# Layer 3 feed-forward: tiles of two 64-row parts, each with its own expert, and two sums in DRAM

## The diff under test

Tiles now hold two parts of 64 rows, and each part has an expert of its own: 48 parts in 24 tiles, all run. The second part's expert is loaded whole for every tile by SyncE into a ring of three buffers. The first part uses the same buffer where its expert is the second part's, the previous buffer where its expert is that of the tile before, and else one of two spare buffers that GpSimd fills by indirect DMAs; these are issued for every tile, and their row numbers lie out of bounds where no load is needed. TensorE reads the place of the first part's weights from a table into a register. Every gate, up and down product becomes two products of 64 output rows. The last of the three inner blocks of down is loaded and multiplied with 128 rows (zeros behind row 96), so down takes 768 KB. Since one tile may now hold a token twice, each part adds into its own DRAM sum; both are read back, turned and added. Weights lie in DRAM as whole rows per partition in place of 512-wide slabs. In layer 0, VectorE's tables change, and a loop over head pairs is written out.

```diff
-    NAMES, TILES, PLACES = 4, 31, 32
+    NAMES, TILES, PLACES = 4, 24, 24
+    PART, PARTS = 64, 48
     INNER = 352
     WIDE = 2 * INNER
-    BUFFERS, ROWS = 4, 3
+    DOWN_AT, ROW = KD * WIDE, KD * WIDE + 3 * D
+    RING, SPARE, ROWS = 3, 2, 3
     INNER_TILES = [(0, P), (P, 2 * P), (2 * P, INNER)]
...
-        self.gate_up = c.sb(own, n + "_gate_up", [P, self.BUFFERS, KD * self.WIDE])
-        self.down = c.sb(own, n + "_down", [P, self.BUFFERS, 3, D])
+        self.weights = c.sb(own, n + "_weights", [P, self.RING + self.SPARE, self.ROW])
+        self.sums = self.weights[:, 0, 0:2 * self.groups * D].rearrange("p (x g d) -> p x g d", x=2, g=self.groups)
...
+    def load_ring(self, c, sp, t):
+
+        q = t % self.RING
+        at = sp.value_load(self.ring_rows[0:1, t:t + 1], min_val=0, max_val=P * (self.experts - 1))
+        wait(sp, self.s("gate_up_units"), t - self.RING + 2 if t >= self.RING else 0)
+        sp.dma_start(self.weights[:, q, 0:self.DOWN_AT],
+                     c.a["l3f_gate_up"][bass.DynSlice(at, P), :]).then_inc(self.s(f"gate_up_landed{q}"), 16)
+        wait(sp, self.s("d_units"), t - self.RING + 2 if t >= self.RING else 0)
+        sp.dma_start(self.weights[:, q, self.DOWN_AT:self.ROW],
+                     c.a["l3f_down"][bass.DynSlice(at, P), :]).then_inc(self.s(f"down_landed{q}"), 16)
+
+    def load_spare(self, c, pool, t, part):
+
+        q, (name, a, z) = t % self.SPARE, (("gate_up", 0, self.DOWN_AT), ("down", self.DOWN_AT, self.ROW))[part]
+        wait(pool, self.s("d_units" if part else "gate_up_units"), t - self.SPARE + 1)
+        pool.indirect_dma_start(self.weights[:, self.RING + q, a:z], None, c.a["l3f_" + name],
+                                bass.IndirectOffsetOnAxis(self.spare_rows[:, t:t + 1], 0),
+                                bounds_check=self.experts * P - 1, oob_is_err=False).then_inc(
+                                    self.s(f"spare_{name}_landed{q}"), 16)
...
+        for t in range(self.RING, self.TILES):
+            self.load_ring(c, sp, t)
+        sp.wait_ge(self.s("d_units"), self.TILES)
+        for x in range(2):
+            sp.wait_ge(self.s(f"added_up{x}"), 16 * self.TILES)
+            sp.dma_start(self.sums[:, x, :, :], self.sum_drams[x][0:self.tokens, :].rearrange(
+                "(g p) d -> p g d", g=self.groups)).then_inc(self.s(f"sum_landed{x}"), 16)
...
     def add_up(self, c, pool, t):
         pool.wait_ge(self.s("y"), t + 1)
-        wait(pool, self.s("added_up"), 16 * t)
-        pool.indirect_dma_start(self.sum_dram, bass.IndirectOffsetOnAxis(self.rows[:, t:t + 1], 0), self.y[:, t % 2, :],
-                                None, compute_op=ALU.add).then_inc(self.s("added_up"), 16)
+        for x, rows in enumerate((self.rows, self.second_rows)):
+            wait(pool, self.s(f"added_up{x}"), 16 * t)
+            lanes = slice(x * self.PART, (x + 1) * self.PART)
+            pool.indirect_dma_start(self.sum_drams[x], bass.IndirectOffsetOnAxis(rows[0:self.PART, t:t + 1], 0),
+                                    self.y[lanes, t % 2, :], None, compute_op=ALU.add).then_inc(
+                                        self.s(f"added_up{x}"), 16)
 
     def pool(self, c, pool):
-        pool.wait_ge(c.sem("tables"), 3)
-        pool.wait_ge(c.sem("rows_empty"), 48)
+        pool.wait_ge(c.sem("tables"), 6)
+        pool.wait_ge(self.s("second_rows"), 16)
+        pool.wait_ge(c.sem("rows_empty"), 64)
         pool.wait_ge(self.s("rows_written"), 16 * self.norm.batches)
         self.gather(c, pool, 0)
+        self.load_spare(c, pool, 0, 0)
         self.gather(c, pool, 1)
+        self.load_spare(c, pool, 0, 1)
         for t in range(self.TILES):
+            if t + 1 < self.TILES:
+                self.load_spare(c, pool, t + 1, 0)
             if t + 2 < self.TILES:
                 self.gather(c, pool, t + 2)
             if t:
                 self.add_up(c, pool, t - 1)
+            if t + 1 < self.TILES:
+                self.load_spare(c, pool, t + 1, 1)
         self.add_up(c, pool, self.TILES - 1)
 
-    def pe_gate_up(self, c, pe, t):
-        q, bank = t % self.BUFFERS, 2 * (t % 2)
+    def halves(self, t, place, at, n):
+
+        return ((slice(0, self.PART), self.weights[:, bass.DynSlice(place, 1), at:at + n].rearrange("p a n -> p (a n)")),
+                (slice(self.PART, P), self.weights[:, t % self.RING, at:at + n]))
+
+    def pe_gate_up(self, c, pe, t, place):
+        q, bank = t % self.RING, 2 * (t % 2)
         pe.wait_ge(self.s("x_turned"), t + 1)
-        pe.wait_ge(self.s(f"gate_up_landed{q}"), 32 * (t // self.BUFFERS + 1))
+        pe.wait_ge(self.s(f"gate_up_landed{q}"), 16 * (t // self.RING + 1))
+        pe.wait_ge(self.s(f"spare_gate_up_landed{t % self.SPARE}"), 16 * (t // self.SPARE + 1))
         wait(pe, self.s("silu"), t - 1)
         wait(pe, self.s("h"), t - 1)
         for k in range(KD):
             for x in range(2):
-                at = k * self.WIDE + x * self.INNER
-                mm = pe.matmul(c.psum[:, bank + x, 0:self.INNER], self.x_turned[:, t % 2, k, :],
-                               self.gate_up[:, q, at:at + self.INNER], start=k == 0, stop=k == KD - 1)
+                for lanes, weights in self.halves(t, place, k * self.WIDE + x * self.INNER, self.INNER):
+                    mm = pe.matmul(c.psum[lanes, bank + x, 0:self.INNER], self.x_turned[:, t % 2, k, lanes], weights,
+                                   start=k == 0, stop=k == KD - 1)
         mm.then_inc(self.s("gate_up_units"), 1)
...
-    def pe_down(self, c, pe, t):
-        q = t % self.BUFFERS
+    def pe_down(self, c, pe, t, place):
         pe.wait_ge(self.s("h_turned"), t + 1)
-        pe.wait_ge(self.s(f"down_landed{q}"), 32 * (t // self.BUFFERS + 1))
+        pe.wait_ge(self.s(f"down_landed{t % self.RING}"), 16 * (t // self.RING + 1))
+        pe.wait_ge(self.s(f"spare_down_landed{t % self.SPARE}"), 16 * (t // self.SPARE + 1))
         wait(pe, self.s("y"), t - 1)
-        for k, (a, z) in enumerate(self.INNER_TILES):
-            mm = pe.matmul(c.psum[:, 6 + t % 2, :], self.h_turned[0:z - a, t % 2, k, :], self.down[0:z - a, q, k, :],
-                           start=k == 0, stop=k == 2)
+        for k in range(3):
+            for lanes, weights in self.halves(t, place, self.DOWN_AT + k * D, D):
+                mm = pe.matmul(c.psum[lanes, 6 + t % 2, :], self.h_turned[:, t % 2, k, lanes], weights, start=k == 0,
+                               stop=k == 2)
         mm.then_inc(self.s("d_units"), 1)
...
+        pe.wait_ge(c.sem("tables"), 6)
+        pe.wait_ge(self.s("h_cleared"), 1)
+        before = None
         for t in range(self.TILES):
-            self.pe_gate_up(c, pe, t)
+            place = pe.value_load(self.first_places[0:1, t:t + 1], min_val=0, max_val=self.RING + self.SPARE - 1)
+            self.pe_gate_up(c, pe, t, place)
             if t + 1 < self.TILES:
                 self.pe_turn_x(c, pe, t + 1)
             if t:
-                self.pe_down(c, pe, t - 1)
+                self.pe_down(c, pe, t - 1, before)
             self.pe_turn_h(c, pe, t)
-        self.pe_down(c, pe, self.TILES - 1)
-        pe.wait_ge(self.s("sum_landed"), 16 * self.groups)
+            before = place
+        self.pe_down(c, pe, self.TILES - 1, before)
         pe.wait_ge(self.s("h"), self.TILES)
-        for m in range(KD):
-            for g in range(self.groups):
-                mm = pe.transpose(c.psum[:, m, g * P:(g + 1) * P], self.sum[:, g, m * P:(m + 1) * P], c.identity[:, :])
-            mm.then_inc(self.s("sum_units"), 1)
+        pe.wait_ge(self.s("y"), self.TILES)
+        for x in range(2):
+            pe.wait_ge(self.s(f"sum_landed{x}"), 16)
+            for m in range(KD):
+                for g in range(self.groups):
+                    mm = pe.transpose(c.psum[:, 4 * x + m, g * P:(g + 1) * P], self.sums[:, x, g, m * P:(m + 1) * P],
+                                      c.identity[:, :])
+                mm.then_inc(self.s("sum_units"), 1)
...
-        for m in range(KD):
-            dve.wait_ge(self.s("sum_units"), m + 1)
-            into = c.residual[:, m, 0:self.tokens]
-            dve.tensor_tensor(into, into, c.psum[:, m, 0:self.tokens], ALU.add).then_inc(self.s("added"), 1)
+        for u in range(2 * KD):
+            dve.wait_ge(self.s("sum_units"), u + 1)
+            wait(dve, self.s("first_added"), u - KD + 1)
+            into = c.residual[:, u % KD, 0:self.tokens]
+            dve.tensor_tensor(into, into, c.psum[:, u, 0:self.tokens], ALU.add).then_inc(
+                self.s("first_added" if u < KD else "added"), 1)
...
             if isinstance(j, int) and j == 1:
                 for st in c.early:
                     st.early_tables(c, dve)
-        self.steps(dve, step)
+            if j == 2:
+                for st in c.early:
+                    st.early_slots(c, dve)
+        for j in range(self.PAIRS):
+            step(j, j % 2, j + 1 < self.PAIRS)
```

(119 more changed lines are left out.)

91 lines of the change are left out of this document (39 added, 52 removed).

## The computation

```python
E, H, I, TOPK = (16, 512, 352, 4)
B, S = (2, 256)
...
x = hidden_states.reshape(n_tokens, h)
flat_expert = topk_idx.reshape(-1)
flat_weight = topk_weight.reshape(-1).astype(hidden_states.dtype)
perm = jnp.argsort(flat_expert)
tok = jnp.repeat(jnp.arange(n_tokens), topk)[perm]
xs = x[tok]
group_sizes = jnp.bincount(flat_expert, length=E).astype(jnp.int32)
gate = jax.lax.ragged_dot(xs, jnp.swapaxes(gate_weight, 1, 2), group_sizes)
up = jax.lax.ragged_dot(xs, jnp.swapaxes(up_weight, 1, 2), group_sizes)
h_act = jax.nn.silu(gate) * up
down = jax.lax.ragged_dot(h_act, jnp.swapaxes(down_weight, 1, 2), group_sizes)
w_sorted = flat_weight[perm]
out = jnp.zeros((n_tokens, h), hidden_states.dtype).at[tok].add(down * w_sorted[:, None])
```

## Where the time went without the edit

| what | before |
|---|---|
| median of three runs | 2171.58 us |
| profiled execution: its own time, its span | 2173.84 us, 2172.0 us |
| TensorE busy over the span | 2009.5 us (93%) |
| first and last gate and up product of the stage start at | 1890.3 us, 2144.8 us |
| indirect adds into the sum: issue to landing, min / median / max | 2.6 / 7.5 / 12.3 us |
| GpSimd idle until the add before had landed | 144.1 us, 26 times |
| the chain of waits from 1990 to 2020 us: each add | 7.43 to 7.71 us, and 0.8 us to the issue of the next |
| TensorE waiting for gathered rows, from 1840 to 2130 us | 12.4 us, 9 times, longest 9.9 us |

### Profiler output for the unedited kernel

The page is one execution under the profiler, slowest core; times in us unless marked ns, Lnnn a source line. Parts: engine busy times, 40 slices in busy tenths (PEclk is TensorE's granted clock), DMA queues, the critical chain, the costliest instruction groups (busy, mean ns, idle before and its releaser), DMA issues.

```text
span 2172.0 us, 37663 instructions
## 1 busy us (share of the span) xinstructions
PE 2009.5 (93%) x14239; PEld 1615.7 (74%) x14239; DVE 1066.6 (49%) x2481; ACT 900.9 (41%) x1840; POOL 505.7 (23%) x358
## 2 busy tenths in 40 slices
PE   6989999987997999986899999999999999799996
PEld 6977777885446878874587777999989998655553
DVE  5546666763114466688737776322344555311111
ACT  3346666432223455566655554422253322222221
POOL 3333332312343211000031110332242010022322
PEclk9999999997998999997999999999999999899998
DMA  3200010238445221141021000222120000699995
GB/s 123 75 27 29 14 42 9 71 110 297 72 88 135 80 75 53 57 156 44 5 72 34 29 15 20 74 64 63 58 77 24 29 29 1 218 294 322 321 322 131
DMA packets 91374, 204.00 MB, mean 94 GB/s; under 512 B 9194, under 2 KB 14414, under 8 KB 89070
## 3 DMA queue, kind: packets, MB, share of 16 engines
q1 hardware_dynamic: 79790, 175.06, 24.6%
q0 software_dynamic: 11424, 26.75, 5.9%
HBM read 184.08 MB, written 21.43 MB: 95 GB/s over the span
## 4 chain that ended last, share of the span: by engine, by line
PE 71%; DMA 12%; DVE 8%; ACT 4%; issue 3%; SPq 1%; POOL 1%; ACTq 0%; DVEq 0%; POOLq 0%
PE psum L106 16%; PE psum L109 15%; PE psum L107 15%; DMA l3f_sum_dram<-l3f_y,l3f_rows 9%; PE psum L900 3%; PE psum L3551 3%; PE psum L3519 2%; PE psum L2742 2%; PE psum L3537 2%; PE psum L926 2%; PE psum L2973 1%; PE psum L2388 1%; PE psum L1534 1%; DMA l0f_weights<-in_slabs_dram 1%; PE psum L139 1%
## 5 line engine op out<-in xcount | busy, mean ns | idle before, releaser
L1534 PE MATMUL psum<-l3f_gate_up,l3f_x_turned 128*128 128x352 f32 x496 | 153.8, 464 | 0.8 <-ACT l3f_x_turned L1593 0.8
L1534 PEld LDWEIGHTS psum<-l3f_gate_up,l3f_x_turned 128*128 128x128 f32 x496 | 92.7, 192 | 47.9 <-issue 1.5
L2179 ACT ACTIVATE l2x_probs<-psum,l2x_shift 100x361 f32<-100x361 f32 x128 | 70.2, 562 | 97.6 <-DVE l2x_shift L2234 97.5
L1816 POOL TENSOR_TENSOR l2x_ctx_lo<-l2x_ctx_raw,l2x_ctx_hi 128x1448 fp32r<-128x1448 f32 x8 | 26.4, 3294 | 315.5 <-ACT l2x_ctx_hi L1824 315.5
L3690 ACT ACTIVATE l0x_probs<-l0x_probs,l0x_lowest 100x361 f32<-100x361 f32 x128 | 75.2, 589 | 42.4 <-DVE l0x_lowest L3855 42.3
L1509 POOL DMA_INDIRECT l3f_sum_dram<-l3f_y,l3f_rows x31 | 49.2, 1587 | 181.0 <-DMA l3f_sum_dram<-l3f_y,l3f_rows 144.1
L1619 DVE TENSOR_TENSOR l3f_h<-l3f_silu,psum 128x352 f32<-128x352 f32 x31 | 16.1, 521 | 151.5 <-ACT l3f_silu L1606 151.5
L106 PE MATMUL psum<-xn_hi,l2f_w_gu_hi 128*128 128x400 f32 x256 | 88.6, 346 | 1.6 <-DVE xn_lo L192 1.3
L107 PE MATMUL psum<-xn_lo,l2f_w_gu_hi 128*128 128x400 f32 x256 | 87.9, 343 | 0.0
L1560 PE MATMUL psum<-l3f_down,l3f_h_turned 128*128 128x512 f32 x186 | 85.1, 593 | 0.8 <-DVE l3f_h_turned L1625 0.8
L448 POOL TENSOR_TENSOR l2f_w_gu_lo<-l2f_raw_gu,l2f_w_gu_hi 128x512 fp32r<-128x512 f32 x32 | 43.0, 1357 | 174.5 <-ACT l2f_w_gu_hi L463 174.5
(11 more groups left out here) (537 smaller groups left out, 6077.8 us busy)
## 6 DMA issues: line engine op xcount, KB each, us to landing
l3f_gate_up<-in_slabs_dram SPq DMA_DIRECT2D x31, 1280.0 KB, 7.7
l3f_down<-in_slabs_dram SPq DMA_DIRECT2D x31, 512.0 KB, 5.0
l0x_w_raw<-in_slabs_dram SPq DMA_DIRECT2D x52, 256.0 KB, 2.6
l0f_weights<-in_slabs_dram SPq DMA_DIRECT2D x8, 1536.0 KB, 17.2
l1x_piece<-in_bit_w_dram SPq DMA_DIRECT2D x8, 1024.0 KB, 6.2
l1f_raw<-in_bit_w_dram SPq DMA_DIRECT2D x8, 1024.0 KB, 9.3
l2f_raw_gu<-in_slabs_dram SPq DMA_DIRECT2D x32, 256.0 KB, 2.7
l3f_down<-in_slabs_dram SPq DMA_DIRECT2D x31, 192.0 KB, 6.9
```

The costliest lines, as they stand in the source:

```text
L1534: mm = pe.matmul(c.psum[:, bank + x, 0:self.INNER], self.x_turned[:, t % 2, k, :], self.gate_up[:, q, at:at + self.INNER], start=k == 0, s ...
L2179: act.activation(self.probs[:, m % 2, g, :], c.psum[0:S, g, 0:C], ACT.Exp, bias=self.shift[:, g:g + 1], scale=self.SCALE, accum_out=self.t ...
```

## A guess before measuring

Three things were taken as near the last stage's 8.23 us pace: TensorE, DMA engines (98% busy) and the chain of adds. 2171.6 - 57.6 (seven tiles) + 14 (dearer tiles) + 5 (end) = 2133 us, range 2115 to 2165.

## On the chip

The kernel needs nearly the same time, 0.37% less.

| | before | after |
|---|---|---|
| median of 6 runs | 2171.47 us | 2163.07 us (2158.97 to 2165.24) |
| ratio, with its 95% interval | | 0.9963 (0.995 to 0.9976) |
| profiled execution: span | 2172.0 us | 2161.5 us |
| first to last start of a gate and up matmul | 254.5 us, 31 tiles | 244.7 us, 24 tiles |
| start of one tile's add to the next, mean | 8.23 us | 10.21 us |

The change won 8 us where 39 were forecast. Seven tiles are gone, as planned, but each of the 24 that are left takes 2 us more. (The first and last starts are those of single matmuls: the 2144.8 us in the page before is the last matmul of a product that starts at 2140.38.) The profile's difference of 10.5 us is 9.8 from the tiles and 2.8 from an earlier start of the stage (1887.5 in place of 1890.3), less 2.1 for the longer end.

A forecast was written before the change was run, and what follows sets the result against it.

The forecast's parts named there:

- Seven tiles of 8.23 us go.: Last stage: seven tiles fewer at 8.23 us from one add to the next, 57.6 us saved, all on the path.
- The two halves overlap.: Gate, up and down products: two products of 64 output rows use different TensorE columns; if overlapping, a tile costs TensorE the same.
- The rival: Halves run one after the other: 7.6 us longer per tile, 182 us, about 2315 us; slower by over 0.2% had chance 0.11.
- A tile costs 8.8 us.: Last stage: each of the 24 tiles left takes 8.8 us, 0.57 us more than before, giving back 14 us.
- GpSimd's five indirect DMAs stand mostly under the wait for the adds.: Each tile: GpSimd issues five indirect DMAs in place of two, mostly under the wait for the adds; no separate size given.
- Few spare loads move anything.: GpSimd's spare loads: each expert has about two parts, so few should move anything; no size given.
- The end grows by 5 us.: After the last add: a second sum to read and turn adds some 5 us.

## Looking back

### Why the prediction had the direction right and the size wrong

The forecast was 2133 us, range 2115 to 2165; measured were 2163.07. Seven tiles fewer were worth some 58 us, and the 24 that are left cost 2.0 us more each, some 48 us, where 14 were forecast. The direction was right, but by a small remainder of the two. The main cause: **in 14 of the 24 tiles the gate and up product starts late, behind two loads that are asked for too late, and either alone keeps the pace above 9.3 us per tile.** One is the ring load, SyncE's load of the second part's expert; the other is the spare load, GpSimd's indirect load for the first part. With four ring buffers in place of three and no other change in its work the kernel took 2158.13 us, without the spare loads alone 2146.22, with both 2121.13. With four buffers and all spare loads kept, but the gate and up one issued ahead of the adds, it took 2127.08.

From the first add to the last the kernel takes 234.90 us, and 194.40 us with four buffers and no spare loads. Of these 40.5 us TensorE stands idle for 29.3. The other 11.2 are its clock: the same products keep it busy 203.52 us at a mean granted clock of 0.95, and 192.31 us at 1.00.

- *Seven tiles of 8.23 us go.* Right: 24 tiles run in place of 31. At that pace they are worth the 57.6 us that were forecast.
- *The two halves overlap.* Right: 32 half products of a tile took 4.95 us where 16 whole ones took 4.90, both at full clock. The rival, halves one after the other at 2315 us, did not come. The Trainium skill, page "TensorEngine Tiling (Array Packing)", section "Key Properties", says that tiles of the array work independently; the trace agrees, with these two numbers.
- *A tile costs 8.8 us.* **This step failed.** It cost 10.2. The sum added up what each engine and the DMA engines have to do in a tile, and took for granted that the loads arrive in time. That the DMA engines were 98% busy before was itself a result of four buffers: with two in place of four, and nothing else changed, the kernel before took 2253.67 us in place of 2171.41, with the DMA engines 76% busy. The changed kernel keeps three, holds one for the tile after, and SyncE asks for a tile's gate and up weights only after the down product of three tiles back. In one traced tile the load was issued at 2001.85 and took 9.1 us; TensorE had 7.5 us of work left and stood from 2009.35 to 2011.81. Over the stage the DMA engines are 81% busy. The work itself had been sized well: with four buffers and no spare loads a tile takes 8.45 us on the mean, and 8.67 us in mid-stage (the last add comes only 4.4 us after the one before).
- *GpSimd's five indirect DMAs stand mostly under the wait for the adds.* This failed too. The wait for the adds shrank with the change: GpSimd stood 144.1 us until an add had landed before, and 16.1 us after. It is busy 130.56 of 234.90 us, so its capacity was enough, but TensorE waits for one of the five: two adds and the spare down load go ahead of the spare gate and up load, which in one traced tile is issued 5.75 us ahead of its product. Issued 10.25 us ahead, as in the kernel of 2127.08 us, it cost little.
- *Few spare loads move anything.* Right, and no comfort: for these inputs none does, and without them GpSimd's queue carries the same 23.1 MB. A load that moves nothing is still issued, queued and waited for: without the spare loads the kernel took 2146.22 us in place of 2163.07.
- *The end grows by 5 us.* It grew by 2.1. The second sum itself costs 4.4, close to the forecast; that the last adds land 2.9 us sooner was not forecast.

Some waits cost more than their length, and that is where most of the 11.2 us of clock arise. After the 2.67 us wait that ends at 1990.29, the gate and up product took 6.60 us in place of 4.95; the granted clock of its first part was 0.50, the lower level of 1.2 GHz, and TensorE had stood idle before. After the 2.63 us wait that ends at 2103.79 it took 4.95 us, at a granted clock of 1.00. Of the 14 waits, five were followed by a product of 6.60 to 7.84 us, 10.3 us over in all; the length of the wait alone does not tell which (2.00 us did it, 2.63 us did not):

```profile
1990.29 6.60 PE L1580 MATMUL psum<-l3f_weights,l3f_x_turned 128*64 x32 [2.67 <-issue]
2082.05 6.65 PE L1580 MATMUL psum<-l3f_weights,l3f_x_turned 128*64 x32 [2.00 <-issue]
2103.79 4.95 PE L1580 MATMUL psum<-l3f_weights,l3f_x_turned 128*64 x32 [2.63 <-DMA l3f_weights<-in_l3f_gate_up_dram]
```
```profile
1990.30:1991.90 1.60, 1.60 (x6) 0.75 (x8) 0.00 (x0) 0.00 (x0) 1.43 (x1) 0.50 0.79 292
2000.60:2005.50 4.90, 4.90 (x34) 2.22 (x33) 0.62 (x2) 0.33 (x1) 3.68 (x3) 1.00 0.74 213
```

The first fence is the timeline, the second the busy time per stretch: after the wait that ends at 1990.29, and a tile later without one.

What stays open: why asking for the gate and up load earlier, with three buffers and the spare loads kept, made the kernel 19 us slower (2182.36 us). From the first add to the last, its TensorE waits 9 us longer for this product, and is busy 10 us longer at a clock of 0.90. The wait fits a spare load that stands behind the next tile's weights, but no run tried that without the spare loads.

### What to carry to other kernels

Before counting on a resource that is 98% busy, ask what keeps it busy: cutting the number of buffers of a stream changes when its loads are asked for, and the time from that moment to the use has to hold the load's landing. A load that is empty by its data still has a landing that someone waits for, so issue it ahead of longer work in the same queue. When removing one wait brings little, look for a second one that ends at the same moment before dropping the theory; only both together show the gain.

### What the runs showed of the hardware

- GpSimd's queue gets little beside large plain loads. In two microseconds of the changed kernel (2006 to 2008) SyncE's queue moved 54 packets of 0.61 MB in all, GpSimd's 49 packets of 0.10 MB: about as many packets, but SyncE's carry 11 KB. The Trainium skill, page "DMA: Bandwidth & Descriptors", section "Queues, rings and completion order", says that a DMA engine goes round the queues that have work, packet by packet; the near equal counts of this stretch fit that, but those of the next two, 50 against 182 and 52 against 294, do not show it, and the trace does not say when both queues had packets ready. No run changed the packets' size.
- Skipped rows leave small packets: the page of the profile counts 15114 packets under 512 B with the spare loads and 8202 without, 6912 or 144 for each of the 48 loads. Its bytes differ by 0.04 MB, but its line for HBM reads falls from 224.56 to 171.09 MB, which is 24 tiles of 1408 and 768 KB. That line counts rows that the packets don't move.
- Changing between products of 64 rows and transposes costs little: a tile without waits takes 8.67 us (from 1999.77 to 2008.44, with four ring buffers and no spare loads) where one of 128 rows took 8.08 before (from 1997.97 to 2006.05). The 0.59 us are spread over the four steps of a tile, 0.14 to 0.16 us each, though the steps last from 0.3 to 4.7 us; that is why they look like the price of the change, which no run took by itself.
